# The last graph layer's two leaky steps, moved from VectorE to ScalarE's parametric rectifier

## The diff under test

The first rectifier takes over the pass that adds the column sum: it computes Prelu(0.2 * row + bias) with slope 5 below zero and the bias built from a weight row scaled by 0.2, which is the negated leaky value (the smaller of u and 0.2 u for u negated). The leaky pass of VectorE goes, four a batch, with its signal. The second is a new step of ScalarE that reads a half of the output's PSUM with slope 0.2 and writes `B.y` in SBUF, at the end of ScalarE's list; the values are no longer scaled by 0.8. VectorE's two passes for each half become one addition of `B.y` to x. TensorE's next writer of that PSUM waits for ScalarE's pass. The order of all other steps stays.

```diff
@@ -111,8 +111,7 @@
         B.out2.1 B.elu2.0 B.stats.1 A.proj1.0 A.proj1.1 A.score1.0 B.norm.1 A.score1.1 A.norm_next.0 B.turn_norm.1
         A.score1.2 A.score1.3 A.turn_norm_next.0 B.edge_sums3.0 B.edge_sums3.1 B.edge_sums3.2 B.edge_sums3.3
         B.edges3.0 A.qk_next.0 A.qk_next.1 B.edges3.1 B.edges3.2 B.edges3.3 B.values3.0 B.values3.1 B.values3.2
-        B.values3.3 B.masks_next.0 B.masks_next.1 A.pv1.0 A.elu1.0 B.masks_next.2 B.masks_next.3 B.slope.0 B.slope.1
-        B.store.0 B.store.1
+        B.values3.3 B.masks_next.0 B.masks_next.1 A.pv1.0 A.elu1.0 B.masks_next.2 B.masks_next.3 B.store.0 B.store.1
     """,
     "ACT": """
         A.v.0 A.exp.0 A.qk.2 A.qk.3 B.turn_norm.0 A.exp.1 A.exp.2 A.turn.0 A.exp.3 A.turn.1 A.turn.2 A.exp.4
@@ -124,7 +123,7 @@
         A.turn.28 A.turn.29 A.turn.30 A.turn.31 A.out0.1 A.halve0.1 B.copy2.1 A.turn_norm.1 B.elu2.0 A.h1.0 A.h1.1
         A.proj1.0 A.proj1.1 A.exp.32 A.turn.32 B.turn_norm.1 A.exp.33 A.exp.34 A.turn.33 A.turn_norm_next.0 A.exp.35
         B.v3.0 A.turn.34 B.edge_sums3.0 B.edge_sums3.1 B.edge_sums3.2 A.qk_next.0 B.edge_sums3.3 A.qk_next.1
-        A.turn.35 B.edges3.0 B.edges3.1 B.edges3.2 B.edges3.3 A.elu1.0
+        A.turn.35 B.edges3.0 B.edges3.1 B.edges3.2 B.edges3.3 A.elu1.0 B.store.0 B.store.1
     """,
     "POOL": """
         B.stats.0 A.qk.2 A.qk.3 A.out0.0 A.out0.1 B.elu2.0 A.stats.1 A.edges_next.0 B.stats.1 A.stats_next.0
@@ -305,13 +304,12 @@
         v3_ok = signal("v3_ok")
         sums3_ok = signal("sums3_ok", NT)
         u3 = signal("u3", NT)
-        leaky3 = signal("leaky3", NT)
         neg3_ok = signal("neg3_ok", NT)
         att3 = signal("att3", NT)
         rd3 = signal("rd3", NT)
         val3_ok = signal("val3_ok", NT)
         o3_psum = signal("o3_psum", 2)
-        slope_part = signal("slope_part", 2)
+        leaky_ok = signal("leaky_ok", 2)
         final_ok = signal("final_ok", 2)
 
 
@@ -700,7 +698,7 @@
                 pe.wait_ge(B.normed.sem, B.normed.at(b, k + 1))
                 if k == 0:
                     if later(b, 1):
-                        pe.wait_ge(final_ok.sem, final_ok.at(b - 1, 2))
+                        pe.wait_ge(leaky_ok.sem, leaky_ok.at(b - 1, 2))
                 turn_norm(B, b, k)
 
             def sums2(b, s, k):
@@ -859,13 +857,18 @@
                 if j == 0:
                     act.wait_ge(s3_psum.sem, s3_psum.at(b, 1))
                 act.wait_ge(sums3_ok.sem, sums3_ok.at(b, j + 1))
-                act.activation(B.probsT[:, G + j, :], B.bank[0][:, :], ACT.Identity,
-                               bias=sj3[:, j:j + 1]).then_inc(u3.sem, 1)
+                act.activation(B.probsT[:, G + j, :], B.bank[0][:, :], ACT.Prelu,
+                               scale=SLOPE, bias=sj3[:, j:j + 1], alpha=1 / SLOPE).then_inc(u3.sem, 1)
 
             def edges3(b, s, j):
                 act.wait_ge(neg3_ok.sem, neg3_ok.at(b, j + 1))
                 act.activation(B.probsT[:, j, :], B.probsT[:, G + j, :], ACT.Exp, scale=-1.0, bias=neg3[:, j:j + 1],
                                accum_out=den3[:, j:j + 1]).then_inc(att3.sem, 1)
+
+            def store(b, s, half):
+                act.wait_ge(o3_psum.sem, o3_psum.at(b, half + 1))
+                act.activation(B.y[:, 2 * half:2 * half + 2, :].rearrange("p t d -> p (t d)"),
+                               B.pair[:, half * N:(half + 1) * N], ACT.Prelu, alpha=SLOPE).then_inc(leaky_ok.sem, 1)
 
             act.wait_ge(consts.sem, CONSTS)
             act.wait_ge(attn_turned.sem, 1)
@@ -878,7 +881,7 @@
                           ("A", "h1"): h1, ("A", "proj1"): proj1, ("A", "elu1"): elu1,
                           ("B", "turn_norm"): turn_norm_b, ("B", "factors"): factors,
                           ("B", "copy2"): copy2, ("B", "elu2"): elu2,
-                          ("B", "v3"): v3, ("B", "edge_sums3"): edge_sums3, ("B", "edges3"): edges3})
+                          ("B", "v3"): v3, ("B", "edge_sums3"): edge_sums3, ("B", "edges3"): edges3, ("B", "store"): store})
 
         @block.vector
         def _(dve):
@@ -910,7 +913,7 @@
                 link(dve.tensor_tensor(prod[:, c, :], w3_raw[:, c, :], a3_bc[:, 0, :], ALU.mult))
                 link(dve.tensor_reduce(out=cmax[:, :], in_=prod[:, c, :], axis=AX.X, op=ALU.add, negate=True))
                 link(dve.tensor_copy(wi3[:, c, :], cmax[:, :].broadcast_to([P, P])))
-            link(dve.tensor_scalar(a3_row[:, :], a3_bc[:, 1, :], -1.0, None, ALU.mult))
+            link(dve.tensor_scalar(a3_row[:, :], a3_bc[:, 1, :], -SLOPE, None, ALU.mult))
             link(dve.tensor_scalar(raw[:, 0, :, :], raw[:, 0, :, :], -1.0 / math.sqrt(DK), None, ALU.mult))
             dve.wait_ge(m1_psum.sem, 1)
             link(dve.tensor_copy(raw[:, 4, :, :].rearrange("p c d -> p (c d)"), A.pair[:, 0:C * D]))
@@ -1146,9 +1149,6 @@
                     dve.wait_ge(maskT_ok.sem, maskT_ok.at(b, 1))
                 row = B.probsT[:, G + j, :]
 
-                dve.scalar_tensor_tensor(out=row, in0=row, scalar=SLOPE, in1=row, op0=ALU.mult,
-                                         op1=ALU.min).then_inc(leaky3.sem, 1)
-                dve.wait_ge(leaky3.sem, leaky3.at(b, j + 1))
                 dve.tensor_tensor_reduce(out=row, in0=row, in1=maskT[:, j, :],
                                          scale=1.0, scalar=3e38, op0=ALU.add, op1=ALU.min,
                                          accum_out=neg3[:, j:j + 1]).then_inc(neg3_ok.sem, 1)
@@ -1160,25 +1160,13 @@
                 dve.wait_ge(att3.sem, att3.at(b, j + 1))
                 dve.reciprocal(rden3[:, j:j + 1], den3[:, j:j + 1]).then_inc(rd3.sem, 1)
                 dve.wait_ge(rd3.sem, rd3.at(b, j + 1))
-                dve.tensor_scalar(B.val[:, j, :], B.val[:, j, :], rden3[:, j:j + 1], 1 - SLOPE,
-                                  ALU.mult, ALU.mult).then_inc(val3_ok.sem, 1)
-
-            def half_of(s, half):
-                return x_mid[s][:, 2 * half:2 * half + 2, :].rearrange("p t d -> p (t d)"), B.pair[:, half * N:(half + 1) * N]
-
-            def slope(b, s, half):
-
-                x, o = half_of(s, half)
-                dve.wait_ge(o3_psum.sem, o3_psum.at(b, half + 1))
-                dve.scalar_tensor_tensor(out=x, in0=o, scalar=SLOPE / (1 - SLOPE), in1=x,
-                                         op0=ALU.mult, op1=ALU.add).then_inc(slope_part.sem, 1)
+                dve.tensor_scalar(B.val[:, j, :], B.val[:, j, :], rden3[:, j:j + 1], None, ALU.mult).then_inc(val3_ok.sem, 1)
 
             def store(b, s, half):
 
-                x, o = half_of(s, half)
-                dve.wait_ge(slope_part.sem, slope_part.at(b, half + 1))
-                dve.scalar_tensor_tensor(out=x, in0=o, scalar=0.0, in1=x,
-                                         op0=ALU.max, op1=ALU.add).then_inc(final_ok.sem, 1)
+                x = x_mid[s][:, 2 * half:2 * half + 2, :]
+                dve.wait_ge(leaky_ok.sem, leaky_ok.at(b, half + 1))
+                dve.tensor_tensor(x, x, B.y[:, 2 * half:2 * half + 2, :], ALU.add).then_inc(final_ok.sem, 1)
 
             batches("DVE", {("A", "stats_next"): stats_a, ("A", "stats"): stats_a, ("A", "half_stats"): half_stats_a, ("A", "norm"): norm_a, ("A", "norm_next"): norm_a,
                           ("A", "turn_norm"): turn_norm_a, ("A", "turn_norm_next"): turn_norm_a,
@@ -1188,7 +1176,7 @@
                           ("B", "masks_next"): masks, ("B", "stats"): stats_b, ("B", "norm"): norm_b, ("B", "turn_norm"): turn_norm_b,
                           ("B", "sums2"): sums2, ("B", "factors"): factors, ("B", "weights2"): weights2,
                           ("B", "out2"): out2, ("B", "elu2"): elu2, ("B", "edge_sums3"): edge_sums3, ("B", "edges3"): edges3, ("B", "values3"): values3,
-                          ("B", "slope"): slope, ("B", "store"): store})
+                          ("B", "store"): store})
 
 
 _INS = ["x", "adj", "L0_gnn_Wq", "L0_gnn_Wk", "L0_gnn_Wv", "L0_gnn_Wo", "L1_gnn_W", "L1_gnn_b", "L1_gnn_attn",
```

## The computation

```python
def _leaky(x):
    return jnp.where(x >= 0, x, 0.2 * x)
Wh = h @ W
s_i = Wh @ a1
s_j = Wh @ a2
e = _leaky(s_i[:, :, None] + s_j[:, None, :])
e = jnp.where(adj > 0, e, -9e15)
attention = softmax(e, axis=1)
h_prime = einsum('bij,bjf->bif', attention, Wh)
return _leaky(h_prime)
```

## Where the time went without the edit

| | |
|---|---|
| median of 3 runs | 1917.69 us (1917.08 to 1921.39) |
| profiled execution, own time | 1921.41 us |
| profiled execution, span | 1919.6 us |
| TensorE busy (matmul) | 1709.7 us, 89% |
| VectorE busy | 1535.8 us, 80% |
| ScalarE busy | 1100.9 us, 57% |
| GpSimd busy | 311.7 us, 16% |
| chain that ended last | PE 51%, DVE 26%, ACT 17% |
| mean granted TensorE clock | 0.98 |

### Its profile

One profiled execution on the slowest core, in us unless ns is written; L12 is line 12 of the kernel. 1 busy time (PEld: TensorE's weight loads), 2 busy tenths in 40 slices (PEclk: granted clock), 3 DMA queues, 4 the chain that ended last, 5 costly groups with the idle time before them and its releaser, 6 DMA issues.

```text
span 1919.6 us, 38259 instructions
## 1 busy us (share of the span) xinstructions
PE 1709.7 (89%) x14304; PEld 1274.0 (66%) x14304; DVE 1535.8 (80%) x3751; ACT 1100.9 (57%) x2419; POOL 311.7 (16%) x445
## 2 busy tenths in 40 slices
PE   2678999999999999999999999999999999999964
PEld 2466586766768676776857677685867767586723
DVE  4355988888898888888888888879888888988763
ACT  0455658475665748565574855566484656658402
POOL 0202120211212021121202121121212112120000
PEclk9899999999999999999999999999999999999977
DMA  2304122230412223141322313131232314122010
GB/s 90 89 34 105 61 66 80 70 108 34 122 57 80 65 77 101 36 120 56 87 67 77 92 55 101 56 108 59 66 90 63 96 53 116 63 69 76 1 56 11
DMA packets 86518, 139.75 MB, mean 73 GB/s; under 512 B 20288, under 2 KB 30656, under 8 KB 86336
## 3 DMA queue, kind: packets, MB, share of 16 engines
q1 hardware_dynamic: 75584, 112.13, 20.2%
q0 software_dynamic: 10752, 25.18, 4.5%
HBM read 61.47 MB, written 8.65 MB: 37 GB/s over the span
## 4 chain that ended last, share of the span: by engine, by line
PE 51%; DVE 26%; ACT 17%; issue 3%; DMA 1%; SPq 1%; POOL 1%; DVEq 0%; ACTq 0%
PE A_ring L609 9%; ACT probs L801 6%; PE A_ring L673 6%; PE B_pair L673 6%; PE B_bank L734 5%; PE A_ring L589 5%; ACT A_probsT L808 5%; DVE B_probsT L1114 3%; PE A_sums L627 3%; DVE probs L996 3%; PE A_ring L469 2%; DVE B_stats L926 2%; PE A_ring L475 2%; PE A_ring L470 2%; DVE A_stats L926 2%
## 5 line engine op out<-in xcount | busy, mean ns | idle before, releaser
L801 ACT ACTIVATE probs<-probs,neg_max 128x512 f32<-128x512 f32 x576 | 414.1, 723 | 120.3 <-DVE neg_max L996 120.3
L996 DVE CUSTOM_DVE_ANT_0 probs<-A_ring,mask 128x512 f32<-128x512 f32 x576 | 387.1, 686 | 93.5 <-PE A_ring L589 75.0
L808 ACT ACTIVATE A_probsT<-A_ring 128x512 f32<-128x512 f32 x576 | 329.8, 596 | 69.2 <-PE A_ring L609 65.4
L1114 DVE SCALAR_TENSOR_TENSOR B_probsT<-r_all,gf,adjT 128x512 f32<-128x512 f32 x512 | 363.0, 754 | 7.5 <-DMA r_all<-r_rows 5.2
L609 PE MATMUL A_ring<-ident,probs 128*128 128x128 f32 x2304 | 347.7, 276 | 15.1 <-DVE neg_max L996 9.6
L609 PEld LDWEIGHTS A_ring<-ident,probs 128*128 128x128 f32 x2304 | 263.3, 140 | 124.5 <-issue 61.1
L589 PE MATMUL A_ring<-k_stack,q_stack 128*128 128x512 f32 x512 | 240.6, 476 | 47.0 <-DMA k_stack<-qk_hi 12.1
L589 PEld LDWEIGHTS A_ring<-k_stack,q_stack 128*128 128x128 f32 x512 | 95.8, 190 | 115.4 <-issue 53.0
L734 PE MATMUL B_bank<-B_probsT,B_val 128*32 128x512 f32 x1024 | 138.1, 612 | 12.2 <-DVE B_probsT L1114 12.2
L734 PE MATMUL B_bank<-B_probsT,gf 128*32 128x512 f32 x1024 | 136.2, 604 | 0.0
L627 PE MATMUL A_sums<-A_probsT,A_val 128*32 128x128 f32 x4096 | 134.7, 275 | 0.0
(11 more groups left out here) (192 smaller groups left out, 3327.9 us busy)
## 6 DMA issues: line engine op xcount, KB each, us to landing
r_all<-r_rows SPq DMA_DIRECT2D x128, 256.0 KB, 3.8
adj_in<-in_adj SPq DMA_DIRECT2D x32, 512.0 KB, 4.4
q_stack<-qk_hi SPq DMA_DIRECT2D x256, 64.0 KB, 2.5
k_stack<-qk_hi SPq DMA_DIRECT2D x256, 64.0 KB, 2.0
x_in<-in_x SPq DMA_DIRECT2D x16, 512.0 KB, 4.0
q_stack<-qk_lo POOLq DMA_DIRECT2D x128, 64.0 KB, 2.3
k_stack<-qk_lo POOLq DMA_DIRECT2D x128, 64.0 KB, 2.4
q_stack<-qk_lo SPq DMA_DIRECT2D x128, 64.0 KB, 2.0
```

Source lines behind the costliest of these rows:

```text
L801: act.activation(probs[:, k % RING, :], probs[:, k % RING, :], ACT.Exp, scale=-1.0, bias=neg_max[:, k:k + 1], accum_out=den[:, k:k + 1]).t ...
L808: act.activation(A.probsT[:, slot, :], bank, ACT.Copy).then_inc(kept.sem, 1)
L996: dve.tensor_tensor_reduce(out=probs[:, k % RING, :], in0=bank, in1=mask[s][:, t, :], scale=1.0, scalar=3e38, op0=ALU.add, op1=ALU.min, ac ...
L1114: last = dve.scalar_tensor_tensor(out=B.probsT[:, u % 2 * G + g, :], in0=r_all[:, g, :], scalar=gf[:, j, h:h + 1], in1=adjT[:, j, :], op0= ...
```

## Forecast, written ahead of the run

TensorE was taken to set the pace for most of the layer, VectorE only at its end. Gains of 6 us at boundaries, about 2.0 and 0.55 in the last batch, 8.5 in all, gave 1909.2 us, 1904 to 1915 in 8 of 10.

## Measured

Run time stayed within half a per cent, down by 0.49%.

The changed kernel takes 1907.5 us (median of 4 runs, 1906.79 to 1911.03); the kernel before, timed beside it, 1917.74 us (1917.08 to 1921.39). The ratio is 0.9951 with a 95% interval of 0.9933 to 0.9968: 10.2 us less, at least 6 and at most 13. The forecast was 1909.2 us.

A forecast was written before the change was run, and what follows sets the result against it.

The forecast's parts named there:

- The edge rows buy next to nothing in 15 of 16 batches: Leaky step off VectorE, about 2.7 us a batch: almost no gain while TensorE is busy with the other stream's product.
- The boundary: Batch end to next batch's statistics: chain 1.89 to about 1.35 us, counted as 0.4 us at each of 15 boundaries, 6 us.
- the edges: Last batch, exponentials behind the leaky step: three waits of 0.52 us and 0.69 us on the first, about 2.0 us gained.
- the output's end: Last batch, passes after the last output product: 0.55 us gained.
- The rival of table loads: Rectifier outside the exponential's table: up to four 1.28 us loads a batch, about 1930 us; slower in any way 0.06.

The follow-up runs named there:

- the kernel with the old wait of 8.51 us: Changed kernel with the edge rows' leaky pass back on VectorE, only the output's rectifier on ScalarE; 1910.66 us, ratio 0.9963 to the kernel before.

## Review

### Why the prediction was right, and where its terms were off

**The main cause.** At each batch's end VectorE had three passes (0.69 and 1.20 us) between TensorE's last output product and the next batch's work, and by the traces only these, of the passes that the change took off VectorE, held TensorE up in the first 15 batches. With ScalarE's pass of 0.60 us and one addition of 0.69 us in their place the next batch started 0.29 us earlier at 14 of the 15 boundaries between batches (from the last output matmul to the next batch's first transposition 7.78 to 7.79 us before and 7.49 to 7.50 after, in every one) and 0.55 us at the last: 4.6 us, the largest part of the 10.2 us that can be placed. With the output's rectifier alone moved, the kernel took 1910.66 us against 1917.33 and its boundaries took 7.49 to 7.50 us. With the edge rows' rectifier alone moved, it took 1914.22 us and its boundaries kept 7.77 to 7.79 us. The rest of what can be placed is in the last batch: 2.3 us ahead of the output product and 0.7 us at the store.

**The edge rows buy next to nothing in 15 of 16 batches.** The forecast said so, since TensorE had waited for the scaled values only once. The traces bear it out: with the edge rows' rectifier alone moved, the values are ready 3.45 us before TensorE takes them (262.64 and 266.09 us), for TensorE is in the other stream's product of 7.14 us. The rival view, that time off a VectorE 80% busy counts wherever it falls, wanted 6.8 us from that kernel. It gave 3.1 us, with 1.9 to 5.8 by the interval. The last batch accounts for 2.3 us of it; the times alone would still allow 3.5 us for all the others together.

**The boundary: right mechanism, size off.** The forecast counted 0.4 us for each of 15 boundaries, 6 us, from TensorE's wait of 0.44 us for VectorE behind the first score passes. The trace gives 0.29 us at 14 of them. The missing part is that those score passes can't start before TensorE has their scores: VectorE, early by 0.5 us, waited 0.22 us for them, and from there its own four steps still bring it 0.15 us late. With the second addition moved out of the boundary, VectorE was early by 2.30 us and the boundary stayed at 7.48 to 7.50 us, while the addition cost 0.32 us further on. The last boundary gave 0.55 us, what the forecast had worked out for the chain without such a cap, since stream A has no scores there.

**The last batch.** The forecast counted 2.0 us for the edges and 0.55 us for the output's end. Its own terms for the edges, three waits of 0.52 us and one pass of 0.69, add up to 2.25 us, and the trace has 2.33 us (9.88 to 7.55 us from the values' copy to the output product). For the end it has 0.73 us: the chain of passes fell from 1.89 to 1.33 us, the 0.56 us that was forecast, and 0.17 us came from GpSimd. There the second DMA issue had stood behind the first, 0.75 us long; now the first half's issue starts 3.5 us ahead of the second's (1898.66 and 1902.12 us). The forecast hadn't looked at GpSimd's queue.

**The rival of table loads**, up to four more of them in each batch and about 1930 us if the rectifier weren't in the exponential's table, didn't come. One ACT_TABLE_LOAD of 1283 ns stands in the changed kernel's trace, as in that of before, and the rectifier's pass took 690 ns where the plain one had taken 693. The Trainium skill, page "ScalarE activation tables: per-element evaluation and per-set limits", section "What a function is on this engine", says that two functions in one set need no switch and that, with the same operands, an instruction costs the same whichever table it reads. The trace agrees with both: no second load, and 690 against 693 ns.

**The sum.** The placed terms are 4.6 + 2.3 + 0.7 = 7.6 us; the forecast's were 6 + 2.0 + 0.55. Measured are 10.2 us, 6 to 13 by the interval. So 7.6 us lies inside the interval, and 2.6 us of the median's gain are not placed; in the profiled runs it is more, since there a lower clock took 1.2 us of the last batch back. The two traces can't place them: the stretch between stream B's two transpositions of one batch, in which stream A's first layer is at work, lasts 75.07 us before and 74.89 after in the mean of 14 batches with a spread (standard deviation) of 0.56 and 0.54 us from batch to batch. That is 2 us for a sum of 14, as much as the difference itself. How far one profiled run strays shows in the kernel with the edge rows' rectifier alone: in its profile it was 8.0 us ahead of the kernel before when the last boundary began (1816.40 and 1824.38 us), though timed only 3.1 us faster as a whole. Whether any of the 2.6 us is the change's is open. That the forecast's total came within 1.7 us of the measured time is therefore partly luck: its boundaries were 1.4 us too large, its last batch 0.5 us too small.

### What to carry to other kernels

Before pricing a pass taken off a busy engine, find the next place where the engine that sets the pace waits for it, and then ask what else that place waits for: a wait of 0.44 us gave back 0.29 us, since the freed engine met its own next input. A pass of VectorE that runs under TensorE's long product for the other stream is hidden already, and taking it away gives nothing until that product is gone, as in the last batch. A step moved off a boundary lands somewhere: follow it, since here the moved addition cost 0.32 us where it landed. At a kernel's end, look at the order of the stores too: a half that is ready earlier takes its DMA issue out of the way of the last one, 0.17 us here.

### What the runs showed of the hardware that was not expected

The last output product, 32 matmuls, took 8.87 us before and 10.04 us after, and 9.92 and 10.07 us with one half of the change alone. It is the same work; the granted clock differs. Stretches before (busy us of each engine and count, then PEclk, the granted clock):

```profile
1900.00:1905.00 5.00, 3.96 (x11) 3.24 (x12) 0.82 (x4) 0.00 (x0) 0.00 (x0) 0.55 0.00 0
1905.00:1910.00 5.00, 4.91 (x23) 3.99 (x21) 0.75 (x2) 0.00 (x0) 0.00 (x0) 1.00 0.00 0
```

and after:

```profile
1885.00:1890.00 5.00, 0.00 (x0) 0.00 (x0) 4.56 (x20) 4.69 (x12) 0.00 (x0) 0.95 0.00 0
1890.00:1895.00 5.00, 4.58 (x11) 3.71 (x12) 0.27 (x1) 0.00 (x0) 0.00 (x0) 0.50 0.00 0
1895.00:1900.00 5.00, 5.00 (x22) 4.29 (x21) 0.69 (x1) 0.60 (x1) 0.75 (x1) 0.87 0.00 1
```

TensorE had idled, and its clock fell to 0.5 (1.2 of 2.4 GHz): before, ahead of the product, which began at 1901.04 us (the mean from 1895 to 1900 us is 0.77); after, about where it began, at 1890.42 us. It came back to full speed later in the product after than before. So 1.2 us of the 3 us that the last batch gained went back to the clock in the profiled run. Whether this comes with the shorter wait (6.18 us against 8.52) isn't shown, as the kernel with the old wait of 8.51 us had the slow product as well, 9.92 us.
